# A vision tower layer on one core: earlier position products, k of one group on ScalarE, two held tiles and a later table load

## The chip, the cores and the metric

The kernel runs on one core of a Trainium2 chip. Its time is the device time of one execution in microseconds. The core's engines are TensorE (PE, with its weight loads as PEld), VectorE (DVE), ScalarE (ACT), GpSimd (POOL) and SyncE (SP), which here only issues DMA transfers.

## What is computed

For 32 images of 64 x 64 x 3: patches of 8, 16 and 32 pixels are projected to 192 features each (64 + 16 + 4 tokens), and a class token makes it T = 85 tokens per image. Then, in float32:

```
h = concat(cls, patches @ W + b)
x = layernorm(h)
q, k, v = x @ Wq * K**-0.5, x @ Wk, x @ Wv         # 8 heads, K = 64, V = 96
rel = relative_shift((q + r_r_bias) @ r_k)         # r_k = pos_emb @ Wrk
attn = softmax((q + r_w_bias) @ k + rel)
h = h + (attn @ v) @ Wo + bo
h = h + gelu(layernorm(h) @ W_in + b_in) @ W_out   # hidden 768
```

## The kernel before, in words

**Tiles.** Four images form a group (q = 0 to 7) of 340 tokens, held as three tiles of 114, 114 and 112 tokens. The products with Wq, Wk, Wv and W_in are made of five passes of float32r matmuls with the weights split in a high and a low part: L749 for q and k (two times four chunks of 128 columns), L763 for v (three tiles, two halves each), L887 for the six chunks of the hidden layer ("up"). Wo (L861, "wo") and W_out (L900, "down", the second layer) are six float32 matmuls per tile of 192 columns; the trace shows such a tile as 12 records.

**Opening.** PE projects the patches (L705); `keep_streaming` (L676) puts in matmuls of zeros of 512 columns, whose result nobody reads, and its result bank is pt_ps. DVE adds the bias of each patch tile (L1098) and counts them in the semaphore `tok_add`. The rows go to memory and come back as h_in; DVE takes mean and variance (L1122, L1109), GpSimd the reciprocal root (L620, L622), DVE normalizes into xn (L1115). `windowed_keys` (L710, products L717) makes the position keys r_k in the banks pt_ps and s_ps1, ScalarE copies them (L1075). Then come the transpose of xn (`xt`, L734), `bias_bands` (L773 and L775 with bias_cols), the eight q and k chunks of group 0, the bands of images 0 and 1 (`rel`, L773 and L775 with q_sb) and v of group 0. The weights of v and of W_in come by DMA in between; ScalarE casts them to the high part (`round_weights`, L1045, L1046) after the evacuation of q and k chunk 2, GpSimd subtracts for the low part (L604).

**Iterations.** Iteration q has eight slots, one for each half of the heads of an image: in even slots `content` (L817) makes the scores of an image, DVE adds the band (L1162), takes the maximum (L1170) and subtracts it (L1172), ScalarE takes the exponential (L977), DVE the sum and its reciprocal (L1181, L1183), GpSimd the product (L637), PE transposes (L829, two slots later), ScalarE copies (L986), PE multiplies with v (L847, three slots later), ScalarE copies the output (L995). The work of the neighbour groups lies between: tables `PLAN_FIRST` (iteration 0), `PLAN` (1 to 6) and `PLAN_LAST` (7) name, for each slot and each of its three parts, which step of which group is issued; every engine walks the same tables in its own order. Iteration q makes q, k, v and the bands of group q + 1, and wo, the second layer norm (`norm2`), its transpose (`x2t`, L872), up and down of group q - 1. After iteration 7 comes `tail`, whose list `TAIL` names what is left of groups 6 and 7.

**Evacuation.** A q chunk is scaled and biased by ScalarE (L959), a k chunk copied by DVE (L1140), v copied by ScalarE (L968) and moved by SP's DMAs to the layout of L847 (L509). The bands go from DVE (L1149) by DMA to memory and back (L519, L521, L531). Up is evacuated by ScalarE with Gelu (L1005), down by DVE (L1216) into y_sb and stored by SP (L544).

**Banks.** There are four work banks. From iteration 1 on, banks 0 and 1 turn for q, k, v and bands, banks 2 and 3 for wo, x2t, up and down: each product takes the next of the two in the order of the plan, and waits until the product before in the same bank is evacuated (semaphore `work_evac`).

**Tables of ScalarE.** Exp and Gelu need different function tables. `gelu_table` (L1007) issues a Gelu on two elements, so that the load of the table comes there; it is called in slot 4 of iterations 1 to 7 and at the start of `tail`. Copies run with either table.

Of the kernel before, what the change touches and what calls it, by code (L numbers as in the profile page):

```python
# [36 lines left out]
D = 192  # L37
# [13 lines left out]
NQ = B // G  # L51
NT = G * T
# [58 lines left out]
def tile_parts(q):  # L111
# [42 lines left out]
    (3, 0): [("norm2", 1)],  # L154
    (4, 0): [("x2t", 0)],
    (5, 0): [("up", 0), ("up", 1)],
# [4 lines left out]
LAST_WO = (7, 1)  # L161
TAIL = [("wo", NQ - 1, 1), ("down", NQ - 2, 1), ("wo", NQ - 1, 2), ("down", NQ - 2, 2), ("x2t", NQ - 1, 0)]
# [4 lines left out]
QUAD_OF = {"norm1": 2, "xt": 1, "qk": 1, "v": 1, "bias": 1, "wo": -1, "norm2": -1, "x2t": -1, "up": -1, "down": -1}  # L167
# [5 lines left out]
def planned(q, slot, part):  # L173

    plan = PLAN_FIRST if q == 0 else PLAN_LAST if q == NQ - 1 else PLAN
    items = [(kind, q + QUAD_OF[kind], n) for kind, n in plan.get((slot, part), ()) if q + QUAD_OF[kind] < NQ]
    if q == NQ - 1 and (slot, part) == LAST_WO:
        items.append(("wo", q, 0))
    return items
# [73 lines left out]
def build(nc, ins, out):  # L253
    with ExitStack() as ctx:
# [81 lines left out]
        rows1 = [h1] * (NQ - 1) + [xn]  # L336
# [128 lines left out]
        def _(sp):  # L465
# [74 lines left out]
            def store_quad(q):  # L540
                for j, (t0, rows) in enumerate(TILES):

                    evacuated(sp, "down", q, j)
                    sp.dma_start(out_rows[q * NT + t0:q * NT + t0 + rows, :],  # L544
                                 y_sb[0:rows, j, :]).then_inc(y_out, 16)
# [27 lines left out]
            for q in range(NQ):  # L573
# [9 lines left out]
                if q > 0:  # L583
                    store_quad(q - 1)
# [87 lines left out]
        def _(pe):  # L672
# [37 lines left out]
            def windowed_keys():  # L710

                pe.wait_ge(ld["rk"], 32)
                pe.wait_ge(tok_add, len(TOK_TILES))
# [219 lines left out]

            windowed_keys()
            pe.wait_ge(ld["const"], 32)
            xt(0, 0, 0)
# [8 lines left out]
        def _(act):  # L945
# [5 lines left out]
            def qk(q, par, i):  # L951
                m = QK_CHUNK[i]
                if m >= QM:
                    return
# [58 lines left out]
            def iteration(q, par):  # L1013
                for slot in range(HALVES):
# [4 lines left out]
                    if slot == GELU_AT.get(q, 0) - 1:  # L1019
                        gelu_table()  # L1020
# [4 lines left out]
                    if slot == GELU_AT.get(q, 0) - 1:  # L1025
                        continue
                    if slot == GELU_AT.get(q, 0):
                        exponentials(lagged(q, par, slot - 1, 0))
                    exponentials(lagged(q, par, slot, 0))

            def tail(q, par):
                gelu_table()
                for slot in range(LAG_VALUES):
                    outputs_copy(lagged(q, par, slot, LAG_VALUES))
                    if slot < LAG_PROBS:
                        probs_copy(lagged(q, par, slot, LAG_PROBS))
                for kind, quad, n in TAIL:
# [53 lines left out]
        def _(dve):  # L1091
# [43 lines left out]
            def qk(q, par, i):  # L1135
                m = QK_CHUNK[i]
                if m < QM:
                    return
# [182 lines left out]
```

## Time and profile before

| | us |
|---|---|
| three runs | 425.47 median, 422.27 to 425.64 |
| profiled execution, its own time | 425.56 |
| its span | 423.6 |
| PE busy | 403.1 (95% of the span) |
| DVE busy | 263.5 (62%) |
| ScalarE busy | 175.4 (41%) |
| GpSimd busy | 91.8 (22%) |
| chain that ended last | PE 86%, DVE 6%, DMA 3%, ScalarE 2%, issue 2% |

The chain of waits is followed back from the last instruction; its shares say where the time lies. The granted clock of PE over the span is 0.971 of 2.4 GHz; a window in which it is 0.50 ran at 1.2 GHz.

### The profile page before, as it was taken

The page shows a single profiled execution, that of the slowest core. Times are in us where ns is not written, and L with a number is a line of the kernel's source. Part 1 is how long each engine was busy: PE and PEld are TensorE (multiplying, and loading weights), DVE is VectorE, ACT ScalarE, POOL GpSimd, SP SyncE. Part 2 cuts the span into 40 slices and gives each one's busy share as a digit, 9 for nine tenths or more (in the row PEclk, how much of TensorE's full clock was granted, in tenths as well). Part 3 has the DMA queues.
Part 4 walks back from the last instruction along what each step waited for, and adds up shares of the span by engine and source line. Part 5 has one row for each costly group of instructions (what it writes and reads, how often), then busy time and mean ns, then how long its engine had stood idle before and what let it go on. Part 6 is the DMA issues. An engine that isn't in the chain of part 4 may idle for free.

```text
span 423.6 us, 12387 instructions
## 1 busy us (share of the span) xinstructions
PE 403.1 (95%) x5010; PEld 369.4 (87%) x5010; DVE 263.5 (62%) x682; ACT 175.4 (41%) x352; POOL 91.8 (22%) x124
## 2 busy tenths in 40 slices
PE   8998998988999999999999999999999999869796
PEld 4997997977989999999999999999999999758786
DVE  1135469676758776696759674967496748774321
ACT  0111352433473437433653365335723482256321
POOL 3041442220223122311312031212130222121200
PEclk9997998789999999999999999999999999989899
DMA  7986565443444233432344144315341435310000
GB/s 249 406 212 201 196 157 130 111 118 86 113 101 96 64 83 104 93 96 55 99 116 97 42 114 115 88 40 129 92 107 30 101 89 119 74 24 11 0 18 25
DMA packets 43976, 44.48 MB, mean 105 GB/s; under 512 B 27040, under 2 KB 35760, under 8 KB 43920
## 3 DMA queue, kind: packets, MB, share of 16 engines
q1 hardware_dynamic: 42432, 42.72, 38.8%
q10 hardware_dynamic: 1456, 0.95, 0.8%
q8 instruction: 40, 0.66, 0.6%
q14 instruction: 16, 0.13, 0.1%
q0 software_dynamic: 32, 0.02, 0.1%
HBM read 20.11 MB, written 15.23 MB: 83 GB/s over the span
## 4 chain that ended last, share of the span: by engine, by line
PE 86%; DVE 6%; DMA 3%; ACT 2%; issue 2%; SPq 1%; ACTq 0%; POOLq 0%; POOL 0%; DVEq 0%
PE work_ps L749 12%; PE work_ps L900 11%; PE work_ps L861 10%; PE work_ps L763 10%; PE work_ps L887 10%; PE ot_ps L847 7%; PE s_ps L817 5%; PE pt_ps L829 5%; PE work_ps L775 4%; PE work_ps L705 3%; PE work_ps L773 3%; PE pt_ps L676 2%; PE work_ps L734 1%; DVE shifted L1172 1%; PE work_ps L872 1%
## 5 line engine op out<-in xcount | busy, mean ns | idle before, releaser
L637 POOL TENSOR_TENSOR arena_p<-arena_p,precip 85x340 f32<-85x340 f32 x64 | 48.1, 752 | 224.6 <-DVE precip L1183 224.6
L1181 DVE TENSOR_REDUCE psums<-arena_p 85x4 f32<-85x340 f32 x64 | 31.4, 491 | 46.9 <-ACT arena_p L977 46.7
L977 ACT ACTIVATE arena_p<-shifted 85x340 f32<-85x340 f32 x64 | 30.4, 486 | 66.8 <-DVE shifted L1172 66.6
L861 PE MATMUL work_ps<-w_o,arena_o 128*114 128x192 f32 (+1 forms) x288 | 52.7, 334 | 2.8 <-ACT arena_o L995 2.8
L1149 DVE TENSOR_TENSOR arena_r<-work_ps,rel_bias 106x508 f32<-106x508 f32 x64 | 40.7, 679 | 19.9 <-PE work_ps L775 18.8
L900 PE MATMUL work_ps<-w_out,hid 128*114 128x192 f32 (+1 forms) x288 | 51.5, 330 | 0.7 <-ACT hid L1005 0.7
L861 PEld LDWEIGHTS work_ps<-w_o,arena_o 128*114 128x114 f32 (+1 forms) x288 | 47.3, 181 | 3.3 <-issue 3.1
L900 PEld LDWEIGHTS work_ps<-w_out,hid 128*114 128x114 f32 (+1 forms) x288 | 45.8, 178 | 1.7 <-issue 1.0
L986 ACT COPY arena_p<-pt_ps 85x340 f32<-85x340 f32 x64 | 27.9, 436 | 44.3 <-PE pt_ps L829 43.5
L847 PE MATMUL ot_ps<-arena_p,arena_v 85*32 85x85 f32 x1536 | 35.9, 242 | 2.4 <-ACT arena_p L986 1.6
L773 PE MATMUL work_ps<-p_sb,q_sb 64*64 64x127 f32 x512 | 35.5, 278 | 1.9 <-ACT q_sb L959 1.9
L847 PEld LDWEIGHTS ot_ps<-arena_p,arena_v 85*32 85x32 f32 x1536 | 29.6, 111 | 8.8 <-issue 5.1
L1172 DVE TENSOR_TENSOR shifted<-st_sb,smax 85x340 f32<-85x340 f32 x64 | 34.7, 542 | 2.2
L775 PE MATMUL work_ps<-p_sb,q_sb 64*42 64x127 f32 x512 | 34.9, 276 | 0.0
L829 PE MATMUL pt_ps<-ident,arena_p 85*85 85x85 f32 x256 | 32.0, 248 | 1.5 <-ACT arena_p L986 1.3
L773 PEld LDWEIGHTS work_ps<-p_sb,q_sb 64*64 64x64 f32 x512 | 27.9, 134 | 6.1 <-issue 2.9
L829 PEld LDWEIGHTS pt_ps<-ident,arena_p 85*85 85x85 f32 x256 | 28.4, 159 | 4.5 <-issue 1.7
L1005 ACT ACTIVATE hid<-work_ps,b_in 128x340 f32<-128x340 f32 x48 | 26.1, 544 | 13.7 <-PE work_ps L887 13.7
L1170 DVE TENSOR_REDUCE smax<-st_sb 85x4 f32<-85x340 f32 x64 | 31.5, 492 | 0.2
L968 ACT COPY v_tiles<-work_ps 114x384 f32<-114x384 f32 (+1 forms) x48 | 22.2, 475 | 20.8 <-PE work_ps L763 20.8
L1162 DVE TENSOR_TENSOR st_sb<-s_ps,arena_r 85x340 f32<-85x340 f32 x64 | 29.6, 503 | 1.1 <-DMA arena_r<-r_scratch 1.1
L959 ACT ACTIVATE q_sb<-work_ps,rw_bias 128x340 f32<-128x340 f32 x32 | 17.4, 543 | 28.9 <-PE work_ps L749 28.9
(121 smaller groups left out, 824.4 us busy)
## 6 DMA issues: line engine op xcount, KB each, us to landing
r_scratch<-arena_r SPq DMA_DIRECT2D x64, 127.0 KB
arena_r<-r_scratch SPq DMA_DIRECT2D x32, 212.5 KB
arena_v<-v_tiles SPq DMA_DIRECT2D x16, 240.0 KB
arena_v<-in_w SPq DMA_DIRECT2D x4, 576.0 KB, 8.8
arena_v<-v_tiles SPq DMA_DIRECT2D x16, 144.0 KB
arena_r<-in_pix SPq DMA_DIRECT2D x4, 384.0 KB, 6.0
r_scratch<-arena_r SPq DMA_DIRECT2D x32, 43.7 KB
out_h<-y_sb SPq DMA_DIRECT2D x16, 85.5 KB
```

The costliest lines, as they stand in the source:

```text
L637: nc.gpsimd.tensor_tensor(probn[:, buf], prob[:, buf], precip[:, buf].unsqueeze(2).to_broadcast([T, HH, T]), ALU.mult).then_inc(probn_done, 1)
L749: last = nc.tensor.matmul(bank[:, 0:NT], w[:, c:c + 128], x[:, :], start=(p == 0), stop=(p == len(passes_of) - 1))
L763: last = nc.tensor.matmul(bank[0:rows, 0:HH * VD], x[:, tok], w[:, c:c + HH * VD], start=(i == 0), stop=(i == len(passes_of) - 1))
L773: nc.tensor.matmul(banks[half][0:LATE_AT, w:w + RW], early(rows, hh), p_sb[rows, hh, T - EARLY_T:T - EARLY_T + RW], start=True, stop=True)
L775: yield half, nc.tensor.matmul(banks[half][LATE_AT:LATE_AT + LATE_T, w:w + RW], late(rows, hh), p_sb[rows, hh, 0:RW], start=True, stop=True)
L829: last = nc.tensor.transpose(pt_ps[0:T, hh * T:(hh + 1) * T], probn[:, buf, hh, :], ident[0:T, 0:T])
L847: last = nc.tensor.matmul(ot_ps[row:row + 32, c * T:(c + 1) * T], v_sb[0:T, par, img, 2 * hh + half, v0:v0 + 32], pt_sb[:, buf, hh, :], st ...
L861: last = nc.tensor.matmul(bank[0:rows, 0:D], ot_sb[:, c, t0:t0 + rows], w_o[:, c, :], start=(c == 0), stop=(c == OC - 1))
L887: last = nc.tensor.matmul(bank[:, 0:NT], w[:, c:c + 128], x[:, :], start=(i == 0), stop=(i == len(passes_of) - 1))
L900: last = nc.tensor.matmul(bank[0:rows, 0:D], hid[:, m, t0:t0 + rows], w_out[:, m, :], start=(m == 0), stop=(m == MH - 1))
L1149: nc.vector.tensor_tensor(raw_sb[0:LATE_AT + LATE_T, n % RAW_RING, :, half, :], ps[0:LATE_AT + LATE_T, 0:HH * RW].rearrange("p (h w) -> p ...
L1172: nc.vector.tensor_tensor(shifted[:, half], st_sb[:, half], smax[:, half].unsqueeze(2).to_broadcast([T, HH, T]), ALU.subtract).then_inc(sh ...
```

## The change

1. In the opening, the wait of PE for all `tok_add` is no longer ahead of `windowed_keys` but behind it, ahead of `xt`; and two more matmuls of `keep_streaming` are issued ahead of `windowed_keys`.
2. The four k chunks of group 1, which are made in slots 0 to 3 of iteration 0, are copied by ScalarE and no longer by DVE (`ACT_KEYS = 1`).
3. The down tiles 1 and 2 of group 5 (`HELD`) are left out in slot 7 of iteration 6 and put in slot 3 (part 0) and slot 4 (part 1) of iteration 7. Since h1 of group 5 must last longer, group 6 has a buffer of its own, h1_last. SP stores tile 0 of group 5 at the end of iteration 6, and the two held tiles with group 6.
4. In `tail`, the Gelu table is loaded after the last output copies and no longer ahead of them. (The changed default of `GELU_AT` concerns iteration 0 alone, where it changes no instruction.)

In the diff, the first `qk` and `tail` are ScalarE's, the second `qk` is DVE's.

```diff
     (2, 0): [("wo", 2), ("norm2", 0)],
-    (3, 0): [("norm2", 1)],
+    (3, 0): [("norm2", 1), ("held", 1)],
     (4, 0): [("x2t", 0)],
+    (4, 1): [("held", 2)],
...
+ACT_KEYS = 1
+HELD = (1, 2)
...
-    items = [(kind, q + QUAD_OF[kind], n) for kind, n in plan.get((slot, part), ()) if q + QUAD_OF[kind] < NQ]
+    items = [("down" if kind == "held" else kind, q + QUAD_OF[kind], n) for kind, n in plan.get((slot, part), ())
+             if q + QUAD_OF[kind] < NQ and not (q == NQ - 2 and kind == "down" and n in HELD)]
...
         h1 = sb("h1", [128, 3, D])
-        rows1 = [h1] * (NQ - 1) + [xn]
+        h1_last = sb("h1_last", [128, 3, D])
+        rows1 = [h1] * (NQ - 2) + [h1_last, xn]
...
-                if q > 0:
+                if q == NQ - 2:
+                    store_quad(q - 1, [j for j in range(len(TILES)) if j not in HELD])
+                elif q == NQ - 1:
+                    store_quad(q - 2, HELD)
+                    store_quad(q - 1)
+                elif q > 0:
                     store_quad(q - 1)
...
             def windowed_keys():
                 pe.wait_ge(ld["rk"], 32)
-                pe.wait_ge(tok_add, len(TOK_TILES))
...
+            keep_streaming(2)
             windowed_keys()
             pe.wait_ge(ld["const"], 32)
+            pe.wait_ge(tok_add, len(TOK_TILES))
             xt(0, 0, 0)
...
             def qk(q, par, i):
                 m = QK_CHUNK[i]
                 if m >= QM:
+                    if q == ACT_KEYS:
+                        ps, free = filled(act, "qk", q, i)
+                        nc.scalar.copy(k_sb[:, par, m - QM, :], ps[:, 0:NT]).then_inc(free, 1)
                     return
...
             def tail(q, par):
-                gelu_table()
                 for slot in range(LAG_VALUES):
                     outputs_copy(lagged(q, par, slot, LAG_VALUES))
                     if slot < LAG_PROBS:
                         probs_copy(lagged(q, par, slot, LAG_PROBS))
+                gelu_table()
...
             def qk(q, par, i):
                 m = QK_CHUNK[i]
-                if m < QM:
+                if m < QM or q == ACT_KEYS:
                     return
```

**PE in iteration 7.** The order of PE's instructions from the weighted values of slot 4 (L847 before, L856 changed) on, before; L872 is x2t, L829 the transpose of the probabilities, L887 up.

```order
L847 MATMUL ot_ps<-arena_p,arena_v 32x85 [waits ot_evac,pt_evac,v_moved]
L847 MATMUL ot_ps<-arena_p,arena_v 32x85 x23
L872 MATMUL work_ps3<-ident,x2 128x114 [waits work_evac2,work_evac3,ln2_step]
L872 MATMUL work_ps3<-ident,x2 128x114
L872 MATMUL work_ps3<-ident,x2 128x112
L872 MATMUL work_ps2<-ident,x2 64x114 x2
L872 MATMUL work_ps2<-ident,x2 64x112
L829 MATMUL pt_ps<-ident,arena_p 85x85 [waits pt_evac,probn_done]
L829 MATMUL pt_ps<-ident,arena_p 85x85 x3
L887 MATMUL work_ps3<-x2_hi,w_hi 128x340 [waits x2_hi_done,w_split,work_evac3]
L887 MATMUL work_ps3<-x2_hi,w_lo 128x340
L887 MATMUL work_ps3<-x2_lo,w_hi 128x340 [waits work_evac3]
```

And changed (L838 is the transpose, L909 down, L881 x2t, L896 up), from the transpose of slot 2 on:

```order
L838 MATMUL pt_ps<-ident,arena_p 85x85 [waits pt_evac,probn_done]
L838 MATMUL pt_ps<-ident,arena_p 85x85 x3
L909 MATMUL work_ps3<-w_out,hid 114x192 [waits work_evac3]
L909 MATMUL work_ps3<-w_out,hid 114x192 x5
L838 MATMUL pt_ps<-ident,arena_p 85x85 [waits pt_evac,probn_done]
...
L856 MATMUL ot_ps<-arena_p,arena_v 32x85 [waits ot_evac,pt_evac,v_moved]
L856 MATMUL ot_ps<-arena_p,arena_v 32x85 x23
L881 MATMUL work_ps2<-ident,x2 128x114 [waits work_evac3,work_evac2,ln2_step]
...
L881 MATMUL work_ps3<-ident,x2 64x114 x2
L881 MATMUL work_ps3<-ident,x2 64x112
L909 MATMUL work_ps2<-w_out,hid 112x192 [waits work_evac2]
L909 MATMUL work_ps2<-w_out,hid 112x192 x5
...
L896 MATMUL work_ps3<-x2_hi,w_hi 128x340 [waits x2_hi_done,w_split,work_evac3]
```

Down tile 1 now stands ahead of the transpose of slot 3, and down tile 2 between x2t and the transpose of slot 4. The second takes bank 2, in which the first part of x2t has just been made, and waits for its evacuation (`work_evac2`); before, the first up chunk was the one that waited for that part's bank.

**ScalarE in iteration 0.** From the first q chunk of group 1 on, before (L959 q, L977 exponential, L986 copy of the transposed probabilities):

```order
L959 ACTIVATE q_sb<-work_ps0,rw_bias 128x340 [waits work_full0,ld_bin]
L977 ACTIVATE arena_p<-shifted 85x340 [waits shifted_done0]
L959 ACTIVATE q_sb<-work_ps2,rw_bias 128x340 [waits work_full2]
L977 ACTIVATE arena_p<-shifted 85x340 [waits shifted_done1]
L959 ACTIVATE q_sb<-work_ps2,rw_bias 128x340 [waits work_full2]
L986 COPY arena_p<-pt_ps 85x340 [waits pt_full]
```

And changed (L973 q, L967 the k copy, L991 exponential, L1000 copy):

```order
L973 ACTIVATE q_sb<-work_ps0,rw_bias 128x340 [waits work_full0,ld_bin]
L967 COPY k_sb<-work_ps1 128x340 [waits work_full1]
L991 ACTIVATE arena_p<-shifted 85x340 [waits shifted_done0]
L973 ACTIVATE q_sb<-work_ps2,rw_bias 128x340 [waits work_full2]
L967 COPY k_sb<-work_ps3 128x340 [waits work_full3]
L991 ACTIVATE arena_p<-shifted 85x340 [waits shifted_done1]
L973 ACTIVATE q_sb<-work_ps2,rw_bias 128x340 [waits work_full2]
L967 COPY k_sb<-work_ps3 128x340 [waits work_full3]
L1000 COPY arena_p<-pt_ps 85x340 [waits pt_full]
```

The k copy comes behind the q chunk of its slot and ahead of that slot's exponential.

**ScalarE in the tail.** From the last exponential on, before (L1009 table load and the two-element Gelu, L995 output copies):

```order
L977 ACTIVATE arena_p<-shifted 85x340 [waits probn_done,shifted_done1]
L1009 ACT_TABLE_LOAD
L1009 ACTIVATE warm<-neg_half 1x2
L995 COPY arena_o<-ot_ps 128x6x85 [waits ot_full]
L986 COPY arena_p<-pt_ps 85x340 [waits ot_full,pt_full] x2
L995 COPY arena_o<-ot_ps 128x6x85 [waits ot_full]
L1001 CAST x2_hi<-work_ps2 128x340 [waits work_full2]
```

And changed (L1023 table load, L1009 output copies, L1015 the cast behind x2t):

```order
L991 ACTIVATE arena_p<-shifted 85x340 [waits probn_done,shifted_done1]
L1009 COPY arena_o<-ot_ps 128x6x85 [waits ot_full]
L1000 COPY arena_p<-pt_ps 85x340 [waits ot_full,pt_full] x2
L1009 COPY arena_o<-ot_ps 128x6x85 [waits ot_full]
L1023 ACT_TABLE_LOAD
L1023 ACTIVATE warm<-neg_half 1x2
L1015 CAST x2_hi<-work_ps2 128x340 [waits work_full2]
```

The load went behind the two output copies and the two copies of transposed probabilities.

## Rows read from the trace of the kernel before

**Rows 1.** Windows by stage: busy time and records of each engine, granted clock, DMA.

```profile
142.00:187.00 45.00, 45.00 (x607) 41.69 (x606) 32.33 (x85) 21.58 (x44) 9.45 (x13) 1.00 0.37 88
```

**Rows 2.** Timeline of the opening: start, us, engine, line, operation, idle time before.

```profile
36.53 0.81 PE L717 MATMUL pt_ps<-x,y_sb 32*128 32x169 f32 x4 [1.83 <-DVE arena_p L1098]
...
36.88 0.96 DVE L1115 TENSOR_SCALAR xn<-h_in,ln_mv,ln_rstd 114x192 f32<-114x192 f32 x3 [0.50 <-POOL ln_rstd L622]
```

**Rows 3.** Windows of 0.5 us on PE: busy (records), granted clock, DMA.

```profile
37.00:37.50 0.50, 0.50 (x6) 0.96 0.61 197
...
44.00:44.50 0.50, 0.50 (x5) 0.71 1.11 406
```

**Rows 4.** Chain that ended last: start, us, engine, tile, line, records.

```profile
8.28 1.72 PE pt_ps L676 x4
...
41.44 7.76 PE work_ps L749 x40
51.11 5.47 PE work_ps L763 x30
```

**Rows 5.** Timeline of ScalarE and GpSimd: the value weights' cast and split.

```profile
45.77 0.82 ACT L1045 CAST w_hi<-arena_o 128x768 fp32r<-128x768 f32 x1
...
48.56 1.82 POOL L604 TENSOR_TENSOR w_blo<-arena_v,w_bhi 128x768 fp32r<-128x768 f32 x1
```

**Rows 6.** DMA issues from 38.3 to 38.8: us from issue to landing last.

```profile
arena_v<-in_w_b SPq DMA_DIRECT2D x1, 384.0 KB, 4.0
```

**Rows 7.** Timeline of iteration 0, slots 2 to 4.

```profile
67.81 0.50 DVE L1140 COPY k_sb<-work_ps 128x340 f32<-128x340 f32 x1
...
69.30 0.49 ACT L977 ACTIVATE arena_p<-shifted 85x340 f32<-85x340 f32 x1 [2.61 <-DVE shifted L1172]
...
70.36 0.29 PE L773 MATMUL work_ps<-p_sb,q_sb 64*64 64x127 f32 x1 [1.91 <-ACT q_sb L959]
```

**Rows 8.** Windows of 1 us: granted clock of PE around four stretches.

```profile
71.00:72.00 1.00, 1.00 (x28) 0.83 (x21) 0.97 (x3) 0.08 (x1) 0.36 (x1) 0.80 0.70 183
...
78.00:79.00 1.00, 1.00 (x9) 0.99 (x8) 0.00 (x0) 0.87 (x3) 0.00 (x0) 0.79 0.00 0
...
97.00:98.00 1.00, 0.00 (x0) 0.00 (x0) 0.96 (x3) 0.39 (x1) 0.00 (x0) 1.00 0.34 61
...
378.00:379.00 1.00, 1.00 (x7) 0.92 (x6) 0.93 (x3) 0.75 (x3) 0.00 (x0) 0.90 0.00 0
...
395.00:396.00 1.00, 0.64 (x4) 0.67 (x5) 0.00 (x0) 0.55 (x2) 0.00 (x0) 0.93 0.00 0
...
399.00:400.00 1.00, 0.51 (x5) 0.35 (x3) 0.86 (x5) 0.44 (x1) 0.00 (x0) 0.86 0.00 0
```

**Rows 9.** Timeline of SP's queue at the end of iteration 0.

```profile
78.61 10.09 SPq L509 DMA_DIRECT2D arena_v<-v_tiles  x12
```

**Rows 10.** Timeline from the end of iteration 6 to slot 5 of iteration 7.

```profile
353.90 2.14 PE L900 MATMUL work_ps<-w_out,hid 128*112 128x192 f32 x12
...
367.20 2.17 PE L861 MATMUL work_ps<-w_o,arena_o 128*112 128x192 f32 x12 [0.80 <-ACT arena_o L995]
...
377.55 0.42 PE L887 MATMUL work_ps<-x_hi,w_hi 128*128 128x340 f32 x1 [2.39 <-DVE x_lo L1208]
...
361.10 0.36 DVE L1190 TENSOR_TENSOR h<-work_ps,h_bo 114x192 f32<-114x192 f32 x1 [1.16 <-PE work_ps L861]
...
376.99 0.50 DVE L1208 TENSOR_TENSOR x_lo<-work_ps,x_hi 128x340 fp32r<-128x340 f32 x1
```

**Rows 11.** Timeline of ScalarE and PE in the tail.

```profile
393.25 1.28 ACT L1009 ACT_TABLE_LOAD   x1
...
394.65 0.56 ACT L995 COPY arena_o<-ot_ps 128x510 f32<-128x510 f32 x1
...
408.15 0.44 ACT L1001 CAST x_hi<-work_ps 128x340 fp32r<-128x340 f32 x1 [6.36 <-PE work_ps L872]
...
395.36 3.67 PE L861 MATMUL work_ps<-w_o,arena_o 128*114 128x192 f32 x12 [2.01 <-ACT arena_o L995]
```

More of the change, by code:

```diff
@@ L166 @@
 GELU_AT = {q: 5 for q in range(1, NQ)}
-QUAD_OF = {"norm1": 2, "xt": 1, "qk": 1, "v": 1, "bias": 1, "wo": -1, "norm2": -1, "x2t": -1, "up": -1, "down": -1}
+QUAD_OF = {"norm1": 2, "xt": 1, "qk": 1, "v": 1, "bias": 1, "wo": -1, "norm2": -1, "x2t": -1, "up": -1, "down": -1, "held": -2}
 PROLOGUE = ([("qk", 0, m) for m in range(2 * QM)] + [("rel", 0, 0), ("rel", 0, 1)]
@@ L538, in skew, with store_quad @@
                 load_band(q, img)
-            def store_quad(q):
-                for j, (t0, rows) in enumerate(TILES):
+            def store_quad(q, tiles=range(len(TILES))):
+                for j in tiles:
+                    t0, rows = TILES[j]
                     evacuated(sp, "down", q, j)
@@ L1018, in iteration @@
                     dense(work, q, slot, 0)
-                    if slot == GELU_AT.get(q, 0) - 1:
+                    if slot == GELU_AT.get(q, 2 * HALVES) - 1:
                         gelu_table()
@@ L1024, in iteration @@
                     dense(work, q, slot, 2)
-                    if slot == GELU_AT.get(q, 0) - 1:
+                    if slot == GELU_AT.get(q, 2 * HALVES) - 1:
                         continue
-                    if slot == GELU_AT.get(q, 0):
+                    if slot == GELU_AT.get(q, 2 * HALVES):
                         exponentials(lagged(q, par, slot - 1, 0))
```

## The prediction

> **What bounds the kernel now.** I read the shares of the chain of waits first, then the windows by stage, then PE's waits and the timeline around each place that the change touches. PE holds 86% of the chain, and in iterations 1 to 6 it has no gap: 45.0 of 45 us, at full clock [rows 1]. A change there pays only by PE time. PE waits in three places, and these are where the change works: the opening (34 to 45 us), iteration 0 (58 to 98) and the last iteration with its tail (358 to 424). Behind such waits PE's granted clock falls to 0.50, which is 1.2 GHz, for a while, and the work that follows takes twice as long. The reader is to see in the rows both the wait and that stretch, since the stretch is worth more than the wait.
>
> **Earlier position products.** PE is free from 36.53 - 1.83 = 34.70 us and waits for the last patch bias of DVE [rows 2]. The clock falls at 37.5 and rises at 44.29 (a window of 0.5 us with 0.71 is 0.29 us low) [rows 3]: 6.8 us at 1.2 GHz. With the change two `keep_streaming` products fill 1.72 us, by the same pair at 8.28 [rows 4], so that the position products start at 36.42, about when they did. They gain nothing by themselves. What goes is the idle time, and with it, I judge, the fall: 6.8 / 2 = 3.4 us. From this comes off about 0.3 us, because `xt` needs xn, which is ready at 36.88 + 0.96 = 37.84 whatever PE does [rows 2]. I take 3.1. The bounds are 0.3 (clock falls all the same, `xt` starts a little earlier) and 3.4. The two added products cost nothing while xn comes at 37.84; without that cover they would cost 1.72.
>
> Behind it v of group 0 starts at 51.11 [rows 4] and needs GpSimd's low part of its weights, ready at 48.56 + 1.82 = 50.38: only 0.7 us of slack. But that chain hangs on PE too: ScalarE's cast at 45.77 [rows 5] comes behind the evacuation of chunk 2 and moves up with it to 42.7. The weights must then be there: issued at about 38.4, they land 4.0 us later, 42.4 [rows 6]. It just fits, and the 3.1 us reach iteration 0.
>
> **k of group 1 on ScalarE.** In slots 0 to 3 of iteration 0 DVE is the bound: add, k copy, maximum, subtract, then ScalarE's exponential, then DVE's sum. A k copy lies ahead of the maximum and takes 0.50 us [rows 7], of which some 0.4 are in the chain, as the next instruction overlaps a little. Three lie ahead of PE's wait at 70.36, which lasted 1.91 us for the q copy that ScalarE issues behind the exponential of 69.30 [rows 7]. So that q copy comes 3 x 0.4 = 1.2 us earlier, less 0.1 in slot 0: 1.1 us. ScalarE's copy of 128x340 out of a work bank costs 0.44 us [rows 11], and it waited 2.61 us ahead of the exponential of 69.30 [rows 7], so that it is hidden; without that cover 4 x 0.44 = 1.8 us would be added.
>
> Then PE's wait is about 0.9 us and no longer 1.9. After the wait of 1.91 the clock was low from 71.6 to 78.4 (windows of 1 us with 0.80 and 0.79) [rows 8], again 6.8 us. At 97 to 98 PE stood idle for the whole microsecond and the clock stayed at 1.00 [rows 8]. I conclude that a gap of 0.9 us leaves it up, and take 3.2 of the 3.4 us. Together 4.3 us; the bounds are 1.1 and 4.5. The part after this is a relay: v tiles, SP's twelve issues, 10.09 us [rows 9], the band's way through memory, the scores of group 1. SP waits for v inside those 10.09 us, so it moves up with v.
>
> **Held tiles.** In slot 7 of iteration 6 two down tiles go, each 2.14 us as its record shows [rows 10], some 4.1 in all. That PE and not DVE is the bound there is seen from DVE's add of wo, which waits 1.16 us for PE at 361.10 [rows 10]. But the transposes of slot 7 must still wait for the probabilities, so I take 3.2 us; bounds 2 and 4.1. In iteration 7 the tiles come back. Tile 1 in slot 3 falls into small gaps and delays x2t by some 0.3 us. Tile 2 is placed behind x2t, where PE waits 2.39 us for x_lo ahead of the first up chunk [rows 10]; but it needs the bank of x2t's first part, and this is given back only when DVE has made x_lo, at 376.99 + 0.50 = 377.49 [rows 10]. So it can't fill that wait: it starts when up used to, and up starts 2.1 + 0.3 (the transpose behind it) + 0.3 later. SP's two stores have the time of all six up chunks before the next down tile needs their rows. Net 3.2 - 2.5 = 0.7 us. The clock stretch behind the wait, from 378.8 on (0.90) [rows 8], I leave as it is. What is late next is up, and behind it the exponentials of slots 4 and 5. Bounds: -1.5 (tile 2 and the ups fall into a longer slow stretch) and 3.
>
> **The later table load.** The load starts at 393.25 and the output copy behind it at 394.65; PE's wo tile waits 2.01 us for that copy and runs at half clock, 3.67 us for 12 records where 2.17 is usual [rows 10, 11]. Without the load the copy starts at about 393.2: 1.45 us. The clock was low from 395.86 to 399.28 (windows with 0.93 and 0.86) [rows 8], 3.4 us, half of it 1.7. With a wait of 0.6 us it should stay up. Sum 3.2; bounds 1.4 and 3.4. The load itself moves behind the last output copy, where ScalarE waited 6.36 us ahead of its cast at 408.15 [rows 11]: hidden; without that cover it costs 1.3.
>
> The Trainium skill, "ScalarE: Activation LUTs", section "Rules for kernel authors", says to budget 2.7 us for each switch to another set. With that figure as an estimate this term would be 1.3 us greater and the time 413.0. The next copy starts 1.40 us after the load here, and that is what the sum uses.
>
> **Sum.** 3.1 + 4.3 + 0.7 + 3.2 = 11.3 us off the profiled execution's own 425.56 gives 414.3 us. The median of the runs, 425.47, is 0.1 below that execution, so nothing is corrected.
>
> **Rivals.**
> A. The clock falls in iteration 0 all the same. For it: the gap of 0.9 us is an estimate, and gaps of 1.8 and 1.9 us were enough [rows 2, 7]. Against: 97 to 98 [rows 8]. Then iteration 0 gives 1.1: 417.5 us.
> B. The last iteration takes more than it gives: low stretches shift onto tile 2 and the ups, the held part is -1.5. For it: tile 2 waits for a bank. Against: slots 0 to 2 are bound by PE. 416.5 us.
> C. Both clock terms of iteration 0 and tail fail, only the waits go: 3.1 + 1.1 + 0.7 + 1.5 = 6.4, 419.2 us.
> D. ScalarE becomes the late one: its copy delays each exponential, 1.8 us lost instead of 4.3 won: 3.1 - 1.8 + 0.7 + 3.2 = 5.2, 420.4 us. Against it are 0.44 and 2.61 us [rows 7, 11]. The same section of the Trainium skill's page "ScalarE: Activation LUTs" gives simple arithmetic to VectorE and not to ScalarE, because VectorE is faster; here ScalarE's 0.44 against DVE's 0.50 us speaks otherwise.
> E. The opening's fall stays or moves into the bands, and one of the others fails too; or the change does not do what it says, because the position products wait for their own weights. Some 4 us or less remain: 422.
> F. Slower: the two down tiles were what kept PE full at the end of iteration 6. Without them the clock falls at 352 us and, with the waits of iteration 7, stays low until 400. Each microsecond low costs half of one (as 6.8 us low are 3.4 us lost), so it decides from 23 us low beyond today's; at 30 us the time is 414.3 + 15 = 429. Against it: low stretches here lasted 3.4 to 6.8 us.
>
> **How the numbers follow.** Chances: forecast 0.45, A 0.20, B 0.12, C 0.10, D 0.04, E 0.05, F 0.04. The forecast's own range is 412.5 to 416.5 (held part up to 3, half a microsecond in each other term). The range to 420.0 takes in A, B and C; its low end, 411.5, is the held part at its upper bound. A measurement of this kernel can tell about 1% (4.3 us) from no change. Faster by more than that: forecast, A, B, C and half of D, 0.89; within 1%: the rest of D and E, 0.07; slower 0.04.
>
> **What would show it.** Opening: granted clock 1.00 from 37 to 45 us, the 40 q and k records under 6.6 us, v at about 48. Iteration 0: PE's wait ahead of the bands of group 1 under 1.1 us and no low window behind it; iteration 1's first q chunk 7.4 us earlier than before. Iteration 7: down tile 2 starts with x_lo's end, not before. Tail: output copy straight behind the last exponential, wo tile 2.0 us. I am wrong if the clock is low behind the shorter gaps, or if v waits for its weights.

## The result and the profile after

The change ran in 417.38 us (median of 4 runs, 416.3 to 419.14) against 424.15 us of the kernel before on the same chip (4 runs, 422.27 to 425.64): a ratio of 0.9858, 95% interval 0.9817 to 0.9899, which is 6.0 us faster; between the two medians lie 6.8. A later set of 11 runs gave 418.33 us and 0.9863 (0.9829 to 0.9897). Slow runs, those more than 1.5% above the fastest of the same kernel, are left out of the ratios, which therefore differ a little from the quotient of the medians. The time lies in the range given and 3 us above the 414.3 forecast. The profiled execution took 417.65 us, its span is 415.9 us (423.6 before, 7.7 more), its mean granted clock 0.992 (0.971 before).

The page's part 1, and PE's clock in the 40 slices:

```profile
PE 396.3 (95%) x5014; PEld 362.8 (87%) x5014; DVE 263.0 (63%) x678; ACT 176.4 (42%) x356; POOL 91.9 (22%) x124
...
PEclk9999999998999999999999999999999999989999
```

Two slices are left in which the clock fell. The share of PE in the chain of waits is down from 86% to 75%:

```profile
PE 75%; DVE 8%; DMA 6%; SPq 5%; issue 3%; ACT 2%; POOLq 0%; POOL 0%; DVEq 0%; ACTq 0%
```

**Opening.** PE's timeline after, against [rows 2, 3, 4] of before:

```profile
35.44 1.88 PE L686 MATMUL pt_ps<-k_sb 128*128 128x512 f32 x4
37.25 0.84 PE L726 MATMUL pt_ps<-x,y_sb 32*128 32x169 f32 x4
```

and the windows of 0.5 us at the two places of [rows 3] (busy, granted clock, DMA), then the chain's pieces of q, k and of v:

```profile
37.00:37.50 0.50, 0.50 (x3) 1.00 0.45 146
44.00:44.50 0.50, 0.50 (x5) 1.00 1.02 360
```

```profile
40.42 6.44 PE work_ps L758 x40
48.77 5.48 PE work_ps L772 x30
```

The clock stayed up, the 40 records took 6.44 us instead of 7.76, and v started 2.3 us earlier. PE finished the patches 0.9 us later than in the profile of before (35.60 against 34.70; over fourteen profiles this lies between 33.6 and 35.6), so that against the end of the patches 3.2 us were won.

**Iterations 0 and 1.** PE's wait for the q copy and its next two waits, then the windows of 1 us around the place where the clock now falls (busy time of PE, PEld, DVE, ACT, POOL, then the clock):

```profile
67.45 0.29 PE L782 MATMUL work_ps<-p_sb,q_sb 64*64 64x127 f32 x1 [1.50 <-ACT q_sb L973]
...
88.48 0.78 PE L743 MATMUL work_ps<-ident,xn 114*128 114x114 f32 x6 [1.72 <-DVE arena_r L1163]
...
92.98 0.42 PE L758 MATMUL work_ps<-x_hi,w_hi 128*128 128x340 f32 x1 [1.77 <-DVE x_lo L1146]
```

```profile
71.00:72.00 1.00, 1.00 (x8) 1.00 (x7) 0.97 (x4) 0.53 (x2) 0.46 (x1) 1.00 0.02 4
...
93.00:94.00 1.00, 1.00 (x5) 0.92 (x6) 0.97 (x2) 0.03 (x1) 0.00 (x0) 0.89 1.07 259
94.00:95.00 1.00, 1.00 (x5) 1.00 (x5) 0.78 (x4) 0.55 (x1) 0.71 (x1) 0.50 0.65 179
```

The wait is 1.50 us, not the 0.9 forecast, and the low stretch behind it is gone all the same. But iteration 1's first q chunk, at 92.98, came 5.1 us earlier and not 7.4, and behind the two waits ahead of it the clock fell for 3.4 us in PE-bound work: 25 records of q and k took 5.78 us there, 4.48 before.

**Last iteration and tail.** PE, then ScalarE:

```profile
360.10 2.17 PE L870 MATMUL work_ps<-w_o,arena_o 128*112 128x192 f32 x12 [0.80 <-ACT arena_o L1009]
...
370.71 3.64 PE L909 MATMUL work_ps<-w_out,hid 128*112 128x192 f32 x12 [2.62 <-DVE x_lo L1222]
...
389.24 2.18 PE L870 MATMUL work_ps<-w_o,arena_o 128*114 128x192 f32 x12 [0.49 <-ACT arena_o L1009]
```

```profile
388.14 0.49 ACT L991 ACTIVATE arena_p<-shifted 85x340 f32<-85x340 f32 x1 [1.00 <-DVE shifted L1186]
388.53 0.56 ACT L1009 COPY arena_o<-ot_ps 128x510 f32<-128x510 f32 x1
...
394.02 1.28 ACT L1023 ACT_TABLE_LOAD   x1
395.31 0.20 ACT L1023 ACTIVATE warm<-neg_half 1x2 f32<-1x2 f32 x1
400.36 0.44 ACT L1015 CAST x_hi<-work_ps 128x340 fp32r<-128x340 f32 x1 [4.85 <-PE work_ps L881]
```

Beside [rows 10, 11] the reader sees what was forecast: the second held tile starts behind x_lo, in fact at half clock (3.64 us for 12 records); the output copy follows the last exponential directly, the wo tile waits 0.49 us instead of 2.01 and takes 2.18 instead of 3.67, and ScalarE still waits 4.85 us behind the moved load.

From this pair alone the 7.7 us read as 2.3 for the opening (3.2 less the 0.9 of the later patches), 1.7 for iterations 0 and 1, where 1.3 were given back, 0.6 for the held tiles and 3.1 for the tail. The experiments show that the first two are the least certain.

### The profile page after: what moved, and what is told of

It is laid out like the page before. It is cut to its first block, busy times and chain, and to the rows that moved or that the text cites. A ratio compares the mean times of both kernels' runs of the same rounds, so it can differ in the third digit from the quotient of the medians.

```text
span 415.9 us, 12394 instructions
## 1 busy us (share of the span) xinstructions
PE 396.3 (95%) x5014; PEld 362.8 (87%) x5014; DVE 263.0 (63%) x678; ACT 176.4 (42%) x356; POOL 91.9 (22%) x124
## 4 chain that ended last, share of the span: by engine, by line
PE 75%; DVE 8%; DMA 6%; SPq 5%; issue 3%; ACT 2%; POOLq 0%; POOL 0%; DVEq 0%; ACTq 0%
PE work_ps L758 11%; PE work_ps L909 11%; PE work_ps L896 9%; PE work_ps L870 9%; PE work_ps L772 9%; PE ot_ps L856 6%; PE s_ps L826 4%; PE pt_ps L838 4%; DMA hid<-in_pix_fine 4%; PE work_ps L784 3%; PE work_ps L782 2%; SPq L514 2%; PE work_ps L715 2%; DMA r_scratch<-arena_r 2%; DVE shifted L1186 1%
## 5 line engine op out<-in xcount | busy, mean ns | idle before, releaser
L991 ACT ACTIVATE arena_p<-shifted 85x340 f32<-85x340 f32 x64 | 30.5, 486 | 66.6 <-DVE shifted L1186 66.5
L909 PE MATMUL work_ps<-w_out,hid 128*114 128x192 f32 (+1 forms) x288 | 53.0, 336 | 3.3 <-DVE x_lo L1222 2.6
L870 PE MATMUL work_ps<-w_o,arena_o 128*114 128x192 f32 (+1 forms) x288 | 51.2, 327 | 1.3 <-ACT arena_o L1009 1.3
L909 PEld LDWEIGHTS work_ps<-w_out,hid 128*114 128x114 f32 (+1 forms) x288 | 47.1, 182 | 4.7 <-DVE x_lo L1222 2.9
L870 PEld LDWEIGHTS work_ps<-w_o,arena_o 128*114 128x114 f32 (+1 forms) x288 | 46.0, 178 | 1.7 <-issue 1.6
L1000 ACT COPY arena_p<-pt_ps 85x340 f32<-85x340 f32 x64 | 27.9, 437 | 44.6 <-PE pt_ps L838 44.0
L1186 DVE TENSOR_TENSOR shifted<-st_sb,smax 85x340 f32<-85x340 f32 x64 | 36.1, 564 | 2.2
L856 PE MATMUL ot_ps<-arena_p,arena_v 85*32 85x85 f32 x1536 | 35.1, 238 | 1.6 <-ACT arena_p L1000 1.6
L856 PEld LDWEIGHTS ot_ps<-arena_p,arena_v 85*32 85x32 f32 x1536 | 28.8, 109 | 7.8 <-issue 4.0
L838 PE MATMUL pt_ps<-ident,arena_p 85*85 85x85 f32 x256 | 31.3, 244 | 1.4 <-ACT arena_p L1000 0.7
L838 PEld LDWEIGHTS pt_ps<-ident,arena_p 85*85 85x85 f32 x256 | 27.6, 154 | 4.2 <-POOL arena_p L647 1.4
L982 ACT COPY v_tiles<-work_ps 114x384 f32<-114x384 f32 (+1 forms) x48 | 22.2, 475 | 19.2 <-PE work_ps L772 19.2
L973 ACT ACTIVATE q_sb<-work_ps,rw_bias 128x340 f32<-128x340 f32 x32 | 17.4, 544 | 28.0 <-PE work_ps L758 28.0
```

Of the source, the lines that this page charges most:

```text
L838: last = nc.tensor.transpose(pt_ps[0:T, hh * T:(hh + 1) * T], probn[:, buf, hh, :], ident[0:T, 0:T])
L856: last = nc.tensor.matmul(ot_ps[row:row + 32, c * T:(c + 1) * T], v_sb[0:T, par, img, 2 * hh + half, v0:v0 + 32], pt_sb[:, buf, hh, :], st ...
L870: last = nc.tensor.matmul(bank[0:rows, 0:D], ot_sb[:, c, t0:t0 + rows], w_o[:, c, :], start=(c == 0), stop=(c == OC - 1))
L909: last = nc.tensor.matmul(bank[0:rows, 0:D], hid[:, m, t0:t0 + rows], w_out[:, m, :], start=(m == 0), stop=(m == MH - 1))
L1186: nc.vector.tensor_tensor(shifted[:, half], st_sb[:, half], smax[:, half].unsqueeze(2).to_broadcast([T, HH, T]), ALU.subtract).then_inc(sh ...
```

## The experiments

Theory: each step is worth what the prediction gave it, except where the relay through SP and DMA bounds the end of iteration 0. Rival: the stretches of low clock that the profile of before shows in the opening and in iteration 0 are not a fixed property of that code, so that their price, read from one execution, is too high.

### Each part alone

`a1_opening`: the wait moved and the two unused products added, nothing else.

```diff
+            keep_streaming(2)
             windowed_keys()
             pe.wait_ge(ld["const"], 32)
+            pe.wait_ge(tok_add, len(TOK_TILES))
```

> Only the opening part on the kernel before: the wait for the patch biases behind the position products, and two more filler products ahead of them. Theory (the clock term is what pays): granted clock 1.00 from 34 to 46 us, v of group 0 starts 2.3 to 3.1 us earlier than 51.1, the kernel 2 to 3 us faster. But iteration 0 keeps DVE's k copies, so its low stretch behind PE's 1.9 us wait stays. Rival (a gain of the opening is lost on the way, because iteration 0 is bound by transfers and GpSimd): v starts earlier but iteration 1 does not, and the time is within 1 us of before.

422.73 us, ratio 1.0008 (0.9971 to 1.0044): nothing that can be measured. Its profile shows the opening at full clock, and a low stretch of 10.2 us in the tail, from 390.7 on, instead.

`a2_k`: only `ACT_KEYS = 1` and its branches.

> Only the k chunks of group 1 copied by ScalarE, on the kernel before. Theory: PE's wait ahead of the bands of group 1 shrinks from 1.9 to about 1.5 us (in the changed kernel it was 1.5), the low stretch of 6.8 us behind it goes, iteration 1 starts 2.5 to 3 us earlier; but if a new gap ahead of group 2's transpose makes the clock fall in iteration 1, 1.3 us are given back: 1.2 to 3 us faster. Rival (the low stretch went because the opening shifted everything, not because of k): the low stretch stays here, and under 1.3 us are won.

422.2 us, 0.9989 (0.9946 to 1.0031): nothing either. Its profile has PE's wait for the q copy at 1.49 us and no low stretch behind it, but one from 84.1 to 87.5 us.

`a3_held`: only the held tiles and their stores.

> Only the two held tiles, on the kernel before. Theory: iteration 6 ends 3.3 us earlier, tile 2 starts when x_lo is done and up is 2.5 us later than without, net 0.5 to 1 us faster. Rival (the end of iteration 6 is set by the exponential table load and the softmax behind it, so that the tiles were free there and cost in iteration 7): 1 us slower or more.

423.81 us, 1.0005 (0.9965 to 1.0044): nothing.

`a4_table`: only `gelu_table()` moved.

> Only the later Gelu table load in the tail, on the kernel before. Theory: the output copy starts 1.4 us earlier, the wo tile takes 2.0 to 2.2 us in place of 3.67 because the clock stays up behind a wait of 0.6 us; 3.1 us faster. Rival (only the wait counts, the clock falls anyway with the waits around it): 1.4 us faster.

420.18 us, 0.9937 (0.9902 to 0.9971), 2.7 us: the one part that shows alone, at about its forecast. The four ratios together make 2.6 us, the whole 6.0. So either the parts need each other, or the single ratios, each uncertain by 1.5 to 1.8 us, hide something.

### The kernel before, profiled once more

> The kernel before, unchanged, profiled once more. Theory (the profiled execution that the prediction was made from was one with many low stretches of the clock, and the low stretches come at other places in other executions): its low stretches are at partly other places and sum to less than 26 us, and iteration 2 starts at 131 to 134 us rather than at 137.0; the span is 418 to 422. Rival (the low stretches of the opening and of iteration 0 belong to the kernel before, and its changed parts remove them): they stand again behind 37.0, 71.5, 88.5, 378.5 and 395.5 us, with iteration 2 at about 137 and the span at 423 to 424.

One execution: 419.82 us, span 417.9, clock 0.983. PE in its iteration 0, and windows on PE:

```profile
66.72 0.29 PE L773 MATMUL work_ps<-p_sb,q_sb 64*64 64x127 f32 x1 [1.92 <-ACT q_sb L959]
```

```profile
37.00:37.50 0.50, 0.43 (x4) 1.00 0.62 197
...
71.00:72.00 1.00, 1.00 (x10) 1.00 0.43 100
78.00:79.00 1.00, 0.98 (x8) 1.00 0.46 111
...
366.00:367.00 1.00, 1.00 (x47) 0.66 0.02 2
370.00:371.00 1.00, 0.11 (x1) 0.50 0.00 0
```

PE waited 1.92 us, as in [rows 7], yet neither the opening nor iteration 0 has a low stretch. Up to PE's last product it had 13.7 us of low clock, 10.2 of them from 366 on; the first profile had 23.9 us, of which the 3.4 from 378.8 on were all that it had in that iteration before the tail. The rival holds: the same code meets the low clock at other places. The Trainium skill, "TensorE: Matmul & The Clock Gate", section "Part 1: The HAM clock gate (the 'warmup' mystery)", says that the number of slow matmuls at the start of one kernel varies from run to run. These two profiles show such a variation over the whole span, with 23.9 and 13.7 us of low clock.

### The whole, less one part

`b6_held_table` (opening and k undone), `b5_no_k` (`ACT_KEYS = None`), `b4_no_held` (the held tiles back in iteration 6):

```diff
-ACT_KEYS = 1
-HELD = (1, 2)
+ACT_KEYS = None
+HELD = ()
```

(`b5_no_k` has the first of the two lines, `b4_no_held` the second, and there the two "held" entries of the plan go as well; `b6_held_table` has the first, and the opening's lines as before.)

> The changed kernel with the opening and k of group 1 as they were before, so the held tiles and the later table load alone. Theory (the tail's part is firm, the clock terms of the opening and of iteration 0 are worth little on the average): about 418 us against some 423.6 before, ratio 0.984 to 0.990, within 1 us of the whole change. Rival (the parts of opening and k are worth what the prediction gave them once all are together, 7.4 us, of which the whole got some): 421 to 423 us, ratio 0.994 to 0.998.

> The changed kernel with k of group 1 by VectorE as before. Theory (GpSimd's split ran beside VectorE's first shifts either way, and SyncE's queue bounds the end of iteration 0): 417 to 418.5 us, at most 1 us above the whole change. Rival (the prediction's term of 4.3 us is real in the whole): about 421 us, ratio 0.995, and a low stretch of the clock behind a wait of 2 to 3 us ahead of the scores of group 1.

> The changed kernel without the held tiles. Theory (in the whole, the products of the held tiles fill waits in the last iteration that would let the clock fall there, as in the profile of the opening alone with 9.2 us of it behind 390.5): 420 to 421 us, ratio 0.992. Rival (the held tiles are worth the 0.7 us of the prediction and no more): about 418 us, ratio 0.987.

| kernel | us, median (runs) | ratio to before | 95% |
|---|---|---|---|
| b6_held_table | 420.47 (12) | 0.9919 | 0.9887 to 0.9950 |
| b5_no_k | 419.01 (12) | 0.9886 | 0.9853 to 0.9919 |
| b4_no_held | 417.82 (6) | 0.9857 | 0.9811 to 0.9903 |
| the change, second set | 418.33 (11) | 0.9863 | 0.9829 to 0.9897 |

Held tiles and table give 3.4 of the 6 us. b6 missed the "within 1 us of the whole": opening and k together are worth some 2.5 us inside the whole, k alone 0.7 to 1.6, with intervals that overlap. Both come out far from the 7.4 forecast. Without the held tiles the time is the same, so that they are worth nothing measurable as they landed.

### The held tile in another bank

The second held tile takes its bank from the other ring, so it no longer waits for the bank that x_lo frees:

```diff
-            ring = PRE_BANKS if item[0] in ("xt", "qk", "v", "rel") else POST_BANKS
+            held = q == NQ - 1 and item == ("down", NQ - 3, 2)
+            ring = PRE_BANKS if held or item[0] in ("xt", "qk", "v", "rel") else POST_BANKS
```

> The changed kernel with the second held tile in a bank of the other ring, so that its products run ahead of the wait for x_lo of the last group's second transposes instead of behind it. Theory (the 2.6 us wait there is what the clock falls behind in the last iteration): no low stretch behind 370 us, clock 0.996, 1 to 2 us faster than the whole change, about 416 us. Rival (VectorE's chain up to x_lo sets that place, and the fall comes wherever TensorE waits next): the same time as the whole change, within 0.5 us, with a fall at another place of the last two iterations.

413.98 us (5 runs, 412.57 to 415.28), 0.9765 (0.9722 to 0.9809). PE in iteration 7, and the clock there:

```profile
367.26 0.78 PE L882 MATMUL work_ps<-ident,x 114*128 114x114 f32 x6 [0.66 <-DVE y_sb L1231]
367.88 2.11 PE L910 MATMUL work_ps<-w_out,hid 128*112 128x192 f32 x12
369.83 0.47 PE L839 MATMUL pt_ps<-ident,arena_p 85*85 85x85 f32 x4
370.67 0.42 PE L897 MATMUL work_ps<-x_hi,w_hi 128*128 128x340 f32 x1 [0.37 <-DVE x_lo L1223]
```

```profile
370.00:371.00 1.00, 0.63 (x6) 1.00 0.00 0
371.00:372.00 1.00, 1.00 (x8) 1.00 0.05 16
```

The tile takes 2.11 us inside the wait that was 2.62 us, up starts at 370.67 instead of 374.45, and the clock stays up. Image 3's scores of iteration 7 come 3.7 us earlier than in the profile of the change (376.1 against 379.8): by estimate 2.1 for the products moved into the wait and 1.7 for half of the 3.4 us of low clock that stood behind it. The theory holds, and it paid more than expected, since I had priced the stretch and not the products.

### Products into the waits of iteration 1

```diff
+            def fill(following, products):
+
+                bank, _ = take(*following)
+                for _ in range(products):
+                    nc.tensor.matmul(bank[:, 0:512], w_hi[:, 0:128], w_hi[:, 128:640], start=True, stop=True)
...
+                if q == 2:
+                    fill(("wo", 0, 1), 7)
...
+                if q == 2 and i == 0:
+                    fill(("wo", 0, 2), 7)
```

> The changed kernel with seven unused products of 128x512 in each of the two waits of 1.7 and 1.8 us around 88 and 92 us, in a bank that is free. Theory (those waits are what the clock falls behind at 93.5 us, and the products of q and k there run at half clock): no low stretch at 90 to 98 us, iteration 2 starts 1 to 1.6 us earlier, about 416 us. Rival (the falls come at their own times, whatever TensorE did before): the low stretch stays at 93.5 or moves a little, and the time is the same within 0.5 us.

418.27 us (5 runs), 0.9873 (0.9831 to 0.9915): as the change. Two filled waits and the windows behind and ahead of them:

```profile
88.15 1.90 PE L740 MATMUL work_ps<-w_hi 128*128 128x512 f32 x7
...
92.72 1.65 PE L740 MATMUL work_ps<-w_hi 128*128 128x512 f32 x6
```

```profile
82.00:83.00 1.00, 1.00 (x48) 0.78 0.35 68
83.00:84.00 1.00, 1.00 (x27) 0.50 0.34 65
...
93.00:94.00 1.00, 1.00 (x6) 1.00 0.26 19
94.00:95.00 1.00, 1.00 (x6) 1.00 1.02 272
```

The clock did not fall behind the filled waits. It fell at 82.6, ahead of them, and iteration 2 began at 133.1 us as in the change (132.9). One profile can't say whether that stretch was a draw of its own or the old one moved; for the time it is the rival that came true.

### The change once more, and the opening without its unused products

> The changed kernel, unchanged, once more, for its spread. Theory (the change moves the kernel to fewer low stretches of the clock, and that is its gain): nearly all of its runs at a mean clock of 0.988 to 0.992 and 416 to 419 us, beside 0.971 to 0.983 of the kernel before. Rival (the four runs seen so far were a lucky draw): clocks from 0.976 to 0.992 and a median of 419 to 420 us.

418.33 us (11 runs, 415.79 to 423.2). Mean granted clocks of the runs: 0.992 five times, 0.988 twice, 0.984 twice, 0.983 twice. So neither theory nor rival is quite right: the first four runs, all at 0.992, were a good draw, and the change still lies well above the kernel before.

`d1_bank_no_stream` is `b1_held_bank` without `keep_streaming(2)` ahead of the position products.

> The changed kernel with the second held tile in the other ring's bank (the edit that gave 413.98 us) and without the two unused products ahead of the position products of the opening; the earlier position products stay. Theory (in seven of seven profiles with those products the clock stayed at 1.00 in the opening and the first scores came 20.3 to 20.6 us after the last patch product, once 22.1; without them it fell in five of six and took 20.6 to 23.5): the position products now start right behind the patches, the first transposes wait 1 to 1.5 us for VectorE's normalisation instead, the clock falls in the opening in some executions, and the time is 414 to 416 us with a wider spread of clocks. Rival (one wait shorter than 1.8 us, with products on both sides of it, does not bring the clock down, and the unused products only cost TensorE 0.5 us): 412.5 to 414 us, clock 0.992 to 0.996, and 19.7 to 20 us from the last patch product to the first scores.

412.76 us (6 runs, 411.41 to 414.21), 0.9727 (0.9682 to 0.9772), the fastest kernel here, though its interval overlaps that of `b1_held_bank`. It ran on another chip than `b1_held_bank`, each against the kernel before on its own chip. (The 22.1 us in the expectation does not stand: from the last patch product to the first scores the seven profiles with the unused products took 20.3 to 20.6.) Its profile shows why the unused products stood there:

```profile
34.41 0.84 PE L727 MATMUL pt_ps<-x,y_sb 32*128 32x169 f32 x4
35.09 0.73 PE L727 MATMUL s_ps<-x,y_sb 32*128 32x169 f32 x4
37.98 1.37 PE L744 MATMUL work_ps<-ident,xn 114*128 114x114 f32 x6 [2.16 <-DVE xn L1129]
```

```profile
36.00:37.00 1.00, 0.00 (x0) 1.00 0.00 0
37.00:38.00 1.00, 0.02 (x1) 0.51 0.58 186
```

The position products run behind the patches, PE waits 2.16 us for xn, and the clock falls for 6.8 us. The way from the last patch to the first scores takes 23.4 us, not 20.3. But this was a run at 0.988; four of the six were at 0.995 to 1.000. Both theories are half right, and the two unused products are not shown to be worth anything in time.

## Stage by stage over fourteen profiles

Stages of the profiled executions in us, read from PE's timelines (last column: how long the clock was low in each, up to PE's last product): O from the last patch product to the first scores; I from there to the first scores of iteration 2; from there to the scores of image 3 in iteration 6 every profile took 211.5 to 211.6; H from there to those of iteration 7; T to the end.

| kernel | O | I | H | T | low clock in O; I; H; T |
|---|---|---|---|---|---|
| before | 23.5 | 78.8 | 35.9 | 39.2 | 6.8; 10.2; 3.4; 3.4 |
| b0_before_again | 20.6 | 75.7 | 36.8 | 39.2 | 0; 0; 10.2; 3.4 |
| a1_opening | 20.3 | 77.9 | 35.7 | 41.7 | 0; 3.4; 3.4; 10.2 |
| a2_k | 23.4 | 75.3 | 36.2 | 39.2 | 6.8; 3.4; 6.8; 3.4 |
| a3_held | 21.4 | 75.7 | 36.4 | 40.5 | 3.4; 0; 6.8; 6.8 |
| a4_table | 20.7 | 77.4 | 36.7 | 36.1 | 3.4; 3.4; 10.2; 0 |
| b6_held_table | 23.5 | 78.7 | 35.3 | 36.1 | 6.8; 6.8; 3.4; 0 |
| b5_no_k | 20.6 | 79.7 | 36.7 | 36.1 | 0; 6.8; 6.8; 0 |
| b4_no_held | 20.5 | 77.0 | 36.0 | 36.1 | 0; 3.4; 6.8; 0 |
| the change | 20.3 | 77.1 | 35.3 | 36.1 | 0; 3.4; 3.4; 0 |
| c0_after_again | 20.3 | 78.1 | 35.5 | 36.1 | 0; 3.4; 3.4; 0 |
| c1_fill | 20.3 | 77.8 | 36.4 | 36.1 | 0; 3.4; 6.8; 0 |
| b1_held_bank | 20.3 | 77.5 | 31.6 | 36.1 | 0; 6.8; 0; 0 |
| d1_bank_no_stream | 23.4 | 74.9 | 31.7 | 36.1 | 6.8; 3.4; 0; 0 |

Read by columns. O: with the opening changed 20.3 to 20.6 in seven of seven and no low clock; unchanged 22.2 in the mean of six, five of them with low clock. I: with k on ScalarE 76.8 in the mean of seven, without 77.7. For O and I together, profiles with both parts have 97.8 (five), those with neither 99.2 (five): 1.4 us. T: 36.1 with the later load, 39.2 to 41.7, mean 40.0, without: 3.9 us. H: 35.9 with the held tiles as landed, 36.2 without: 0.3. Taken apart, the scores at the start of iteration 7 come 3.1 us sooner with them (5.4 us behind the stage's start, not 8.5), and the rest of H takes 2.8 longer (30.5 against 27.7 in the mean), near the 3.2 and 2.5 forecast. The sum is 5.6 us, where 6.0 and 5.8 were measured. T stands clear of its scatter, and O nearly; in I the two groups run from 74.9 to 78.1 and from 75.7 to 79.7, and O and I together from 97.4 to 98.4 with both parts and from 96.3 to 102.3 with neither.

The runs that were only timed say the same. The 77 of the kernel before that entered the later ratios had mean clocks from 0.968 to 0.984, 0.976 in the mean; among them each 0.001 went with 0.36 us of span. The 14 of the change had 0.990 in the mean: 0.014 more, or 5.1 us by that slope, beside 5.8 us less of mean span (415.9 against 421.7). Most of the gain goes along with fewer stretches of low clock. It is a correlation, for a wait that vanishes takes its own time and the stretch behind it along.

## Why the prediction was right, and where it was not

**Right:** faster by more than 1%, within the range. The middle iterations did not change. The tail, forecast at 3.2 us, gave 3.1 in the profiles without other low stretches and 2.7 alone; the load was hidden where it went. The second held tile waited for its bank, as said, and the held part was worth next to nothing (0.7 forecast, 0.3 measured in the mean, 0 in the runs). Rival B saw that low clock would fall on tile 2, though it did not turn the part into a loss. The time is rival A's (417.5 us), but not by its mechanism: no low stretch followed the q wait in the profile of the change.

**Luck.** The time lies outside the 412.5 to 416.5 that the prediction called the forecast's own. The forecast gain was 11.3 us and the measured one 6.0, or 6.8 between the medians; the time is only 3.1 us off because the prediction subtracted from one execution of 425.56 us, 1.4 above the median of the four runs. Its own range also adds up wrongly: the held part at its upper bound of 3 gives 412.0, not 411.5. And its remark under rival D sets float32 copies, 0.44 against 0.50 us, against the Trainium skill, "ScalarE: Activation LUTs", section "Rules for kernel authors"; the speed that this row gives for VectorE is for bfloat16, so the two do not contradict each other.

**Wrong, step 1, the opening's term of 3.1 us.** The mechanism was right and the size was off: 1.8 us in the mean of the profiles. I took the 6.8 us of low clock of one execution [rows 3] as what the code always pays. Six profiles of an unchanged opening show 6.8 three times, 3.4 twice, and 0 once.

**Wrong, step 2, the 4.3 us of k.** This is the larger miss: 0.9 us in the mean of the profiles, which their scatter does not tell from nothing, and 0.7 to 1.6 in the timed runs of `b5_no_k`. Its firm part is the distance from image 1's scores to image 2's: 7.4 to 7.5 us in all seven profiles with k on ScalarE, 8.0 where VectorE copies and the clock stays up. That is 0.6 us, where I had 1.1: PE's wait became 1.49 to 1.50 in these seven, not 0.9, from 1.91 to 1.92 in the other seven. One reason is seen in DVE's subtraction of slot 0. It took 1.40 to 1.42 us in the seven profiles with k on ScalarE and 0.76 to 0.81 in the others; in the profile of the change more of it lies beside GpSimd's split of weights, which did not move up with DVE. That the split is the cause is argued, not shown by a run of its own:

```profile
58.84 1.41 DVE L1186 TENSOR_TENSOR shifted<-st_sb,smax 85x340 f32<-85x340 f32 x1
```

```profile
58.05 1.84 POOL L614 TENSOR_TENSOR w_blo<-arena_v,w_bhi 128x768 fp32r<-128x768 f32 x1
```

The 3.2 us on top rested on "a gap of 1.9 us brings the clock down, one of 0.9 does not". That step was an inference from one stretch. The gap of 0.9 us never came about, so it stays untested. With the wait of 1.91 us the clock fell within 1.3 us behind it in four of seven profiles (6.8 us low once, 3.4 three times) and not in `b0_before_again`, `a1_opening` and `a3_held`; with 1.49 us it fell there in none of seven. So this stretch did go, but its average price was near 1.2 us, not 3.4, and the clock fell later instead: between 82 and 98 us in seven of seven profiles with k on ScalarE, in four of seven without. In the mean stage I has 3.9 us of low clock with k on ScalarE and 4.4 without.

**Wrong, step 3: "the 3.1 us reach iteration 0" and go on to iteration 2.** From image 3's scores to iteration 1's first q chunk it took 16.4 to 17.0 us in the seven profiles in which the opening was unchanged, or slow as in `d1_bank_no_stream`, and 17.4 to 18.7 in the seven where it was changed and kept its clock. There SP's queue is on the path (SPq and DMA have 11% of the chain), and it waits for a band to reach memory before it loads it back. The prediction said that SP waits for v inside its twelve issues and so moves up with v. In the profile of the change the chain from 67.7 to 90.0 us runs over SP's queue and its transfers alone: for the band ahead of the twelve issues 2.6 us pass from the end of its store to its load, 1.8 before, and the issues then follow one another in 8.4 us without a wait for v, where they took 10.09 [rows 9].

```profile
68.86 3.48 DMA r_scratch<-arena_r
72.36 0.32 SPq L536
```

```profile
74.33 8.44 SPq L514 DMA_DIRECT2D arena_v<-v_tiles  x12
```

The band behind the twelve issues can be slow too. SP's queue of `b0_before_again`, with 1.7 us from the end of the band's store to its load:

```profile
82.92 0.74 SPq L521 DMA_DIRECT2D r_scratch<-arena_r  x2
85.36 0.78 SPq L531 DMA_DIRECT2D arena_r<-r_scratch  x2
```

and of the change, with 2.6:

```profile
83.71 0.72 SPq L526 DMA_DIRECT2D r_scratch<-arena_r  x2
87.05 0.78 SPq L536 DMA_DIRECT2D arena_r<-r_scratch  x2
```

From 66 to 98 us the longest such trip, of a store and the load right behind it in the queue, took 2.5 to 3.5 us in each of the seven profiles whose opening was changed and kept its clock, and 1.8 to 2.2 in the seven others. Why the trip is longer when the opening is early is open; no run here separates it. Nor did any run explain why the opening alone gave 1.0008.

## What to carry to other kernels

Take the price of a clock stretch from several executions: the wait that you remove is certain, the stretch behind it is a draw, and the next wait may bring the clock down in its place. If a tile of work is moved to fill a wait, see that it does not need what the wait is for; here the choice of one bank was worth 4 us, more than any one part of the change. When parts of a change measure zero alone, undo them in the whole as well before you call them worthless: the opening and k together showed 2.5 us only there.

## What the runs showed of the hardware

The granted clock fell behind waits of very different length: it stayed up behind 1.92 us in one execution of the kernel before, and fell in the same execution at 366.3 us, where the longest wait of the microseconds just ahead was 0.82 us. Behind the tail's wait of 2.0 us the clock was low in five of five profiles, in none of nine where it was 0.49. In the opening it fell during or behind PE's wait for the last patch bias in five of the six profiles that have it, even in `a4_table`, where it lasted 0.54 us, and not in `b0_before_again`, where it lasted 1.83. In the twelve profiles without the bank edit it always fell once between 366 and 379 us, in the two with it never. A float32 copy of 128x340 from a work bank took 0.43 us on ScalarE (the median of the change's four k copies) and 0.50 on VectorE [rows 7], and VectorE's subtraction of 85x340 took 1.41 us beside GpSimd's split, where 0.56 is the mean of its 64 and 0.51 the median.
